# Layer 0: the fourth filter spectrum is copied ahead of the high part of x

**Trace summary.** How to read it: one execution, slowest core, us unless ns; L and a number is a source line. 1 busy time by engine, 2 the same in 40 slices (tenths; PEclk the granted TensorE clock), 3 DMA queues, 4 the chain that set the end, 5 groups by cost and what they waited for, 6 DMA issues and landing times.

```text
span 2003.7 us, 35040 instructions
## 1 busy us (share of the span) xinstructions
PE 1891.9 (94%) x11046; PEld 1656.4 (83%) x11046; DVE 1465.8 (73%) x2976; ACT 1111.6 (55%) x2062; POOL 417.0 (21%) x374
## 2 busy tenths in 40 slices
PE   5999999996999899957999999999999999999997
PEld 4888888885899889956888888888888888888886
DVE  3888888887566688846777777777777777777774
ACT  4888888885566677734444444444444444444442
POOL 2666666664444200000000000000000000000000
PEclk9999999998999999977999999999999999999999
DMA  5688888775333598861121212121212121212200
GB/s 175 219 270 274 289 293 287 271 272 198 107 98 99 181 287 279 279 213 64 64 85 60 88 57 90 55 92 53 94 51 96 51 97 50 97 49 98 77 32 22
DMA packets 184169, 281.13 MB, mean 140 GB/s; under 512 B 14286, under 2 KB 126644, under 8 KB 179860
## 3 DMA queue, kind: packets, MB, share of 16 engines
q1 hardware_dynamic: 184084, 280.10, 41.8%
HBM read 178.60 MB, written 101.45 MB: 140 GB/s over the span
## 4 chain that ended last, share of the span: by engine, by line
PE 53%; issue 1%; DVE 1%; DMA 1%; SPq 0%; ACT 0%; POOLq 0%; POOL 0%; ACTq 0%; DVEq 0%
PE c_ps_g L1498 39%; PE c_ps_m L1476 5%; PE c_ps_m L1507 2%; PE c_ps_y L1533 1%; PE c_ps_m L1509 1%; PE c_ps_y L1591 1%; PE c_ps_m L1591 1%; PE c_ps_m L1508 1%; DMA c_yf<-y_spec 1%; PE c_ps_s L1576 0%; PE c_ps_y L1592 0%; PE c_ps_m L1592 0%; PE c_ps_s L1547 0%; PE c_ps_g L1550 0%; DVE c_wi_l L1441 0%
## 5 line engine op out<-in xcount | busy, mean ns | idle before, releaser
L1267 POOL TENSOR_TENSOR c_rstd<-c_var_eps,c_neg_half 128x4 f32<-128x4 f32 x32 | 32.3, 1008 | 1077.9 <-DVE c_var_eps L1405 1077.9
L1190 ACT ACTIVATE c_yo<-c_ps_y,c_shift,c_rstd 128x256 f32<-128x256 f32 x128 | 61.9, 564 | 168.6 <-DVE c_shift L1413 168.6
L1498 PE MATMUL c_ps_g<-c_ch,c_wi_l 128*128 128x512 f32 x384 | 154.4, 402 | 0.0
L1498 PE MATMUL c_ps_g<-c_nh,c_wi_l 128*128 128x512 f32 x384 | 153.7, 400 | 0.0
L1498 PE MATMUL c_ps_g<-c_xh,c_wh_l 128*128 128x512 f32 x384 | 152.2, 396 | 0.0
L1498 PE MATMUL c_ps_g<-c_xl,c_wh_h 128*128 128x512 f32 x384 | 152.1, 396 | 0.0
L1498 PE MATMUL c_ps_g<-c_xh,c_wh_h 128*128 128x512 f32 x384 | 151.9, 396 | 0.0
L1498 PE MATMUL c_ps_g<-c_ch,c_wi_h 128*128 128x512 f32 x384 | 151.6, 395 | 0.0
L1498 PE MATMUL c_ps_g<-c_cl,c_wi_h 128*128 128x512 f32 x384 | 151.5, 395 | 0.0
L1498 PE MATMUL c_ps_g<-c_nl,c_wi_h 128*128 128x512 f32 x384 | 151.4, 394 | 0.0
L1498 PE MATMUL c_ps_g<-c_nh,c_wi_h 128*128 128x512 f32 x384 | 151.0, 393 | 0.0
(11 more groups left out here) (218 smaller groups left out, 6158.0 us busy)
## 6 DMA issues: line engine op xcount, KB each, us to landing
w_spec<-a_spec SPq DMA_DIRECT2D x32, 1088.0 KB, 8.2
m_w<-w_spec SPq DMA_DIRECT2D x34, 1024.0 KB, 7.0
a_xt<-in_x_t SPq DMA_DIRECT2D x64, 256.0 KB, 3.4
a_xn<-in_x_n SPq DMA_DIRECT2D x64, 256.0 KB, 5.0
x_t<-a_x1t SPq DMA_DIRECT2D x64, 256.0 KB, 4.5
s_x<-x_t SPq DMA_DIRECT2D x64, 256.0 KB, 3.0
y_spec<-x_spec SPq DMA_DIRECT2D x64, 256.0 KB, 5.4
c_x<-x_t SPq DMA_DIRECT2D x32, 512.0 KB, 4.1
```

Source lines behind the costliest of these rows:

```text
L1190: nc.scalar.activation(yo[:, b], ps_y[:, b], ACT.Identity, bias=shift[:, b:b + 1], scale=rstd[:, b:b + 1]).then_inc(s_yo, 1)
L1267: nc.gpsimd.tensor_tensor(rstd[:, :], var_eps[:, :], neg_half[:, :], ALU.pow).then_inc(s_rstd, 1)
L1498: last = nc.tensor.matmul(out, stationary, moving, start=(count == 0), stop=(count == total - 1))
```

**Timings so far.**

| what | value |
|---|---|
| time, median of 3 (lowest to highest) | 2004.91 us (2003.54 to 2005.52) |
| profiled execution, its time and its span | 2005.56 us, 2003.7 us |
| TensorE busy over the span | 1891.9 us (94%) |
| VectorE busy | 1465.8 us (73%) |
| ScalarE busy | 1111.6 us (55%) |
| GpSimd busy | 417.0 us (21%) |
| spectrum copy `a_spec<-a_ps_w` (L317), x256 | mean 408 ns |
| high part of x `a_xh<-a_xt` (L343), x63 up to 620 us | mean 616 ns |
| high part of adj `a_ah<-a_at` (L350), x63 up to 620 us | mean 417 ns |
| low part of x on GpSimd (L410) | mean 1288 ns |
| residual on GpSimd (L417) | mean 1290 ns |
| low part of adj on GpSimd (L422) | mean 747 ns |
| low part of the taps on VectorE (L535), every fourth unit | 0.71 us |

**Reference program.**

```python
in_degrees = jnp.sum(adj, axis=-1)
norm = jnp.power(in_degrees + 1e-06, -0.5)[..., None]
f_hom = jnp.einsum('bnd,de->bne', x, theta) * norm
f_hom = jnp.einsum('bnm,bmd->bnd', adj, f_hom) * norm
f_het = jnp.einsum('bnd,de->bne', x, W_h)
gate = jax.nn.sigmoid(jnp.einsum('bnd,de->bne', x, W_t) + b_t)
x = _layernorm(x + jax.nn.elu(gate * f_hom + (1.0 - gate) * f_het))
...
h = _bn(_conv1d(h, conv2_w, 8), bn2_g, bn2_b, bn2_m, bn2_v)      # layer 1, 17 taps
```

**Change tried.** In ScalarE's list for one step, the copy of the fourth spectrum (`spectra_out(t - 7, 3)`) moves from between the high parts of `x` and `adj` to ahead of both. No instruction is added or taken away, and the other engines' lists stay as they are.

```diff
                     nc.scalar.activation(ex[:, :, :], below[:, :, :], ACT.Exp, scale=-1.0).then_inc(s_ex, 1)
+                if ahead(7):
+                    spectra_out(t - 7, 3)
                 if live(1):
                     p = i - 1
                     r = (n - 1) % RING
                     reached(act, s_in[r], (k * (UNROLL // RING) + (n - 1) // RING + 1) * (16 * 2))
                     reached(act, s_gp, p - 1)
                     nc.scalar.activation(xh[:, v], xt[:, r], ACT.Copy).then_inc(s_xh, 1)
-                if ahead(7):
-                    spectra_out(t - 7, 3)
-                if live(1):
-                    p = i - 1
-                    r = (n - 1) % RING
                     reached(act, s_hom, p - 1)
                     nc.scalar.activation(ah[:, v], at[:, r], ACT.Copy).then_inc(s_ah, 1)
```

**Predicted.** The prediction took TensorE as the bound in layer 0 (95.94 us busy in 100), VectorE close behind (89.21). Saving 60 units x 0.3 us = 18 us gave a forecast of 1987 us, range 1979 to 2001.

**Outcome.** Run time stayed within half a per cent, down by 0.15%.

The kernel after takes 2000.87 us (median of 20 runs, 1998.26 to 2003.58), the kernel before 2003.73 us (median of 20). The ratio is 0.9985, with a 95% interval of 0.9978 to 0.9992: faster by 3 us (1.6 to 4.4 us by the interval), where 17 to 18 us were forecast, and just inside the upper end of the range given, 2001 us.

What follows compares the result with a forecast made beforehand.

Steps and rivals of the forecast that it cites:

- TensorE waits for the fourth spectrum's copy: Layer 0: the next unit's first spectrum matmul waits for ScalarE's copy, about 0.41 us, 53 times between 100 and 500 us.
- The ceiling is 26 us: Layer 0: the most the change could save, 64 units x 0.41 us = 26 us.
- 60 units give 0.3 us each: Layer 0: the expected saving, 60 units x 0.3 us = 18 us.
- VectorE's chain: VectorE's work per layer 0 unit: about 6.5 us, mean near 6.67 us with a 0.71 us taps subtraction every fourth unit.
- a unit of 6.75 us: Layer 0: the unit time expected after the change, about 6.75 us, against 7.04 us before.
- The high part of x lands 0.45 us later: ScalarE in layer 0: with the spectrum copied first, the high part of x comes 0.45 us later.
- GpSimd's operations still end before TensorE wants the low part of adj: Layer 0: GpSimd's three operations behind the high part of x (1.29, 1.29, 0.75 us) end just before TensorE's need.
- The strongest way to the other side: GpSimd late for the degree matmuls: TensorE waits 0.6 us, not 0.4, giving 2017 us; slower by over 0.2%: chance 0.06.

**Why the prediction was wrong.**

The main cause of the small gain is a second loop through the engines, which the change itself made as long as the one that it cut. ScalarE now makes the high part of x about 0.4 us later against TensorE; GpSimd's subtraction for the low part starts as much later; a tiny sum on VectorE (epsilon on 128x2 variances) is held up until that subtraction ends; the gating product is next in VectorE's row; and TensorE's gate matmuls wait for the product. The number that shows it: with that sum moved behind the gating product, the changed kernel took 1990.3 us and not 2000.9 us, and the mean unit (one pass over two graphs) 6.84 us and not 7.04 us, while the same move in the unchanged kernel brought only 2.5 us. With VectorE's order kept and GpSimd's subtraction cut in two, the sum took 0.19 us and not 0.74 us in the median, and the changed kernel 1998.0 us.

Point by point:

- *TensorE waits for the fourth spectrum's copy in nearly every unit, about 0.41 us.* Right. The profile attributed 53 waits to it between 100 and 500 us before and 2 after, and the time from the last product's start to the next spectrum's start fell from 0.53 to 0.16 us.
- *The ceiling is 26 us, and 60 units give 0.3 us each.* The multiplication was sound and the 0.3 us was not: the mean unit went from 7.09 to 7.04 us, so it was 0.05 us.
- *VectorE's chain takes 6.5 us a unit, 6.67 us with the taps, so a unit of 6.75 us is possible.* This is the step that failed. The chain was added up as if VectorE depended on no one between the difference (the row ahead of the sum) and the gating product. The row of the sum in the timeline before had 0.32 us for 128x2 elements, where another sum over 128x2 elements took 0.16 us, and ended with GpSimd's subtraction. With the high part of x later, this row grew to about 0.75 us in most units and the product came too late: TensorE's weight load for the gate waited for it 53 times between 100 and 500 us, 0.33 us each.
- *The high part of x lands 0.45 us later, and GpSimd's operations still end before TensorE wants the low part of adj.* Right on both (0.42 us; no wait for it in the kernel after), but the list of who waits for GpSimd was too short. VectorE waited for it as well, without a semaphore.
- *The strongest way to the other side: GpSimd ends too late for the degree matmuls, which read the low part of adj, and TensorE waits there.* It didn't come in the changed kernel. It appeared, at under 0.2 us in 32 units between 100 and 500 us, only with GpSimd's subtraction cut in two.

With the small sum moved out of the way the prediction's own sum is nearly met: 6.84 us a unit against the 6.75 us foreseen. What is over comes from every fourth unit, in which VectorE also makes the low part of the taps and which takes about 7.25 us; the others take about 6.7 us. That 2000.9 us still lies inside the range of 1979 to 2001 us is luck: no step of the prediction led to so small a gain.

**What to carry to other kernels.**

When a wait is taken out by reordering an engine's list, the instruction that was pushed back is a cost: follow it through all engines behind it, and compare how much slack each consumer has with the time that the change should save. Here the gating product had 0.5 us of slack; the delay (0.42 us) and the saving (0.37 us at the spectrum) came to more than that. A row whose duration varies at the same shape, or is long for its size, can be a hidden wait: look at what ends when it ends. Small instructions that nobody needs soon should not be placed in front of the one that another engine waits for.

**What the runs showed of the hardware.**

In these kernels a VectorE instruction on 128x2 elements took 0.15 to 1.2 us according to what GpSimd did: in the changed kernel it ended within 0.05 us of the end of GpSimd's subtraction in 50 of 51 units, and the profile counts the time in which it is held up as busy, not as idle. It waited for whole instructions. With the GpSimd subtraction cut in two halves of 0.72 us it ended 0.68 us ahead of the second half in the median, and where it started just behind the gap between two instructions it was held up for the whole of the second (1.21 us at 127.33 in the kernel before). The gating product, with one input in PSUM and one in SBUF, ran at its usual 0.69 us beside the same subtraction. The Trainium skill says in "SBUF — State Buffer", section "Who interferes with whom", that a VectorE instruction with two SBUF inputs contends with a GpSimd instruction that reads SBUF, and one with at most one SBUF input outside the 2-port modes doesn't; the traces agree with both (the sum was held up to 0.74 us in the median, the gating product kept its 0.69 us).

The sum written with one SBUF input and a constant was held up just as long (median 0.75 us, kernel time 2001.6 us). The Trainium skill says in "VectorE: DVE Perf Modes", section "What auto-detection actually checks", that an instruction with a single source takes a mode that uses both ports when source and destination are in SBUF with outermost dimensions that are both even, or equal; the run is in accord with that, but it can't show by which path the sum was held up, and a one-input form outside such a mode wasn't tried.
